# A norm's statistics and shift moved between VectorE and GpSimd, with new engine orders

## The chip, the cores and the metric

The kernel runs on one core of a Trainium2 chip. The metric is the device time of one execution, in microseconds (us). The engines are named as in the profile: PE is TensorE, DVE is VectorE, ACT is ScalarE, POOL is GpSimd and SP is SyncE, which issues DMAs.

## The reference

The input is 64 graphs of 128 nodes with 128 features (float32), and an integer adjacency of 128x128 for each. Four graph networks are applied one after the other, each followed by a residual and a norm without weights:

```
def _layernorm(x, axis=-1, eps=1e-05):
    m = jnp.mean(x, axis=axis, keepdims=True)
    v = jnp.var(x, axis=axis, keepdims=True)
    return (x - m) / jnp.sqrt(v + eps)

x = _layernorm(x + L0(x, adj))   # gated graph network, 3 layers of a GRU
x = _layernorm(x + L1(x, adj))   # attention with 4 heads of 32
x = _layernorm(x + L2(x, adj))   # attention whose score depends on the edge type 1..4
x = _layernorm(x + L3(x, adj))   # attention with one head
```

## The kernel before

The graphs are handled four at a time. Such a group is a tile of 128 nodes x 512 columns (`W`, four graphs of `P` = 128 columns). There are 16 groups; group number modulo 4 is `Z`, which chooses the buffers and the two PSUM banks `b0`, `b1` of the group.

The first half (`part_1_turns`) computes L0 for all graphs, in 48 turns and 2 more that drain. The second half (`part_2_beats`) computes L1, L2, L3 and all four norms as a software pipeline over the 16 groups: in beat number `b`, each engine goes through its hand-written list, `PE_ORDER`, `ACT_ORDER`, `DVE_ORDER` or `POOL_ORDER`. An entry `(age, name, n)` is the step `name` of stage `n` for group `b - age`. Each engine issues its list strictly in this order, and waits on semaphores where a step needs another engine's result. There are 16 + 6 beats (`OLDEST` = 6). The lists `*_EARLY` put some steps of the second half into turns of the first: among them the first norm's statistics of groups 0 to 3 (turns 36 to 44).

The steps that the prediction follows, on the engine that does each:

- Norm `n` (0 to 3) of a group. DVE `statistics` (L745): four `bn_stats` instructions, one for each graph, over 128 columns. DVE `moments` (L753, L755): a small memset and four `bn_aggr`, which make mean and variance. POOL `deviation`: `ve` = variance + eps (L479), then `rstd` = `ve` to the power -0.5 (L485). DVE `shift` (L762): `nmr` = -mean x rstd. ACT `normalise` (L570, L574): four instructions `rstd` x value + `nmr`, the result of which PE transposes.
- Heads (L1). PE `transpose` 0 (L940), ACT `copy_x` 0 (L579), PE `values` 0 (L945), ACT `copy_values` (L583) and `copy_s` (L588), PE `transpose_s` 0 (L952), ACT `high_rows` (L593), DVE `low_rows` (L778, L779) and `expand` (L784). Then for each head PE `scores` (L962 to L964), ACT `scale` (L608), DVE `maxima` (L800), PE `transpose_p` (L973, L977) and ACT `exponential` (L615), and at last PE `mix_heads` 0 to 3 (L986), DVE `inverse` 0 and `divide` 0 (L804, L809), and POOL `residual` (L499).
- Edge types (L2). Norm 1, PE `transpose` 1, ACT `copy_x` 1 and `scale_x` 0 (L600), POOL `scale_x` 1 to 3 (L489), PE `edge_scores` 0 to 3 (L1011, L1013), DVE `join` 1 to 3 (L793), ACT `leaky` (L611), DVE `maxima` 4, PE `transpose_p` 4, ACT `exponential` 4, PE `mix` 1 (L996), DVE `inverse` 1 and `divide` 1 (L804, L815).
- One head (L3). Norm 2, PE `transpose` 2, `values` 1, `transpose_s` 1, `scores` 5, `transpose_p` 5 and `mix` 2, with the steps of ACT and DVE that belong to them; then norm 3 and the store to HBM by SP.
- DVE `masks` (L770 to L772) prepares the edge types of a group; POOL `bias` (L493) adds a row to the first norm's result.

In `statistics`, the four instructions and their sources before the change are these:

```
for g in range(G):
    src = (y2_graph(it, Z, g), x3[:, Z, cols(g)], y[:, Z, cols(g)], y[:, Z, cols(g)])[n]
    last = V.bn_stats(stats[:, Z, n, g, :], src)
last.then_inc(ln_dve[Z] if n else first_stats, 1)
```

`bn_stats` writes six numbers for its input: count, mean and summed squared deviation of the even elements, and the same three of the odd ones. `bn_aggr` joins the two sets.

## Time and profile before

| | |
|---|---|
| Time, median of 3 runs | 732.82 us (732.22 to 733.55) |
| Time of the profiled execution | 733.87 us |
| Its span, first to last instruction | 732.1 us |
| PE busy | 671.2 us (92%) |
| DVE busy | 557.6 us (76%) |
| ACT busy | 496.8 us (68%) |
| POOL busy | 232.9 us (32%) |
| Mean granted PE clock | 0.965 of full speed |

The first half fills about the first 318 us and the second half the rest. The second half has a regular part, about 395 to 670 us, in which one period is one group; before it the pipeline fills and after it it drains. PE's busy time counts modelled ends of pipelined matmuls, so two matmuls in a row overlap by up to 0.16 us. Idle time of an engine matters where that engine sets the pace.

### The profile page before, as it was taken

Reading aid. Unit: us, or ns where it says so; the run is one execution under the profiler, and the core shown is the slowest. Engines: PE = TensorE matmul, PEld = TensorE weight load, DVE = VectorE, ACT = ScalarE, POOL = GpSimd, SP = SyncE. Lnnn points to the kernel's source line nnn. Section 1 sums busy time; section 2 is a strip of 40 time slices with the busy share of each in tenths; the row PEclk is TensorE's granted clock in tenths of the full one; section 3 lists DMA queues with packets and bytes.
Section 4 is the critical chain, followed back from the end, with each engine's and each line's share of the span. In section 5 each row is a group of like instructions: output and inputs, shape, how many; then the busy total and the mean of one; then the engine's idle time right before and its main releaser. Section 6 shows DMA issues by size and latency. Waiting matters only on the chain.

```text
span 732.1 us, 12185 instructions
## 1 busy us (share of the span) xinstructions
PE 671.2 (92%) x4313; PEld 569.3 (78%) x4313; DVE 557.6 (76%) x1590; ACT 496.8 (68%) x1036; POOL 232.9 (32%) x264
## 2 busy tenths in 40 slices
PE   5999999999999999958989999999999999999763
PEld 3778777878777767647889889898888988899752
DVE  5588988888888878872467888888888888877552
ACT  3576767676777687642567777877778777787542
POOL 0122222222222322211245343553435534355410
PEclk9999999999999999986899999999999999999985
DMA  5302030303030301000000101111001100000000
GB/s 126 87 0 87 1 87 0 87 2 87 1 86 1 87 1 58 1 29 1 16 2 14 30 1 30 31 30 30 4 27 30 30 16 10 7 17 15 16 14 29
DMA packets 45580, 22.48 MB, mean 31 GB/s; under 512 B 3152, under 2 KB 45520, under 8 KB 45520
## 3 DMA queue, kind: packets, MB, share of 16 engines
q1 hardware_dynamic: 44304, 21.70, 10.8%
q8 instruction: 34, 0.56, 0.3%
q14 instruction: 26, 0.21, 0.1%
q10 hardware_dynamic: 1216, 0.00, 0.1%
HBM read 17.51 MB, written 4.19 MB: 30 GB/s over the span
## 4 chain that ended last, share of the span: by engine, by line
PE 52%; DVE 22%; ACT 17%; POOL 5%; issue 3%; DMA 0%; SPq 0%; POOLq 0%; ACTq 0%; DVEq 0%
ACT x L574 6%; POOL rstd L485 4%; PE bank_a L859 3%; PE bank_b L859 3%; PE bank_a L862 3%; PE bank_a L860 3%; PE bank_b L862 3%; PE bank_b L860 3%; DVE nmr L762 2%; DVE top L800 2%; PE bank_a L866 2%; ACT score L608 2%; PE bank_a L901 2%; DVE y L815 2%; DVE stats L745 2%
## 5 line engine op out<-in xcount | busy, mean ns | idle before, releaser
L468 POOL TENSOR_TENSOR zh<-z_g,h_t 128x512 f32<-128x512 f32 x32 | 41.2, 1288 | 152.8 <-ACT z_g L553 152.8
L800 DVE TENSOR_REDUCE top<-score 128x4 fp32r<-128x512 f32 x96 | 64.8, 675 | 26.2 <-ACT score L608 25.5
L499 POOL TENSOR_TENSOR x<-x_t,x 128x512 f32<-128x512 f32 x16 | 24.8, 1548 | 147.9 <-DVE x_t L809 147.9
L485 POOL TENSOR_TENSOR rstd<-ve,minus_half 128x4 f32<-128x4 f32 x64 | 64.6, 1010 | 5.0
L541 ACT CAST h_hi<-h_t 128x512 fp32r<-128x512 f32 x32 | 19.9, 622 | 50.1 <-DVE h_t L716 50.1
L489 POOL TENSOR_TENSOR prob_t<-x_t,edge_a_c 128x512 f32<-128x512 f32 x48 | 49.2, 1040 | 10.1 <-ACT x_t L579 10.1
L468 POOL TENSOR_TENSOR zh<-z_g,x_t 128x512 f32<-128x512 f32 x16 | 20.6, 1290 | 97.3 <-ACT z_g L553 97.3
L608 ACT ACTIVATE score<-bank_a 128x512 f32<-128x512 f32 x40 | 23.7, 592 | 25.0 <-PE bank_a L964 24.9
L479 POOL TENSOR_TENSOR ve<-mv,eps 128x4 f32<-128x4 f32 x64 | 12.8, 201 | 80.7 <-DVE mv L755 80.7
L608 ACT ACTIVATE score<-bank_b 128x512 f32<-128x512 f32 x40 | 23.7, 591 | 20.7 <-PE bank_b L964 20.7
L615 ACT ACTIVATE prob_t<-bank_a 128x512 f32<-128x512 f32 x48 | 28.3, 596 | 9.9 <-PE bank_a L977 9.2
L550 ACT ACTIVATE n_g<-npre,b_ih_c 128x512 f32<-128x512 f32 x48 | 34.9, 727 | 0.0
L719 DVE TENSOR_TENSOR h_lo<-h_t,h_hi 128x512 fp32r<-128x512 f32 x32 | 22.1, 692 | 16.3 <-ACT h_hi L541 16.2
L716 DVE TENSOR_TENSOR h_t<-nzn,zh 128x512 f32<-128x512 f32 x48 | 33.2, 692 | 1.6
L986 PEld LDWEIGHTS bank_a<-fv,prob_t 128*128 128x128 f32 x256 | 33.4, 203 | 0.8 <-ACT prob_t L615 0.8
L1013 PE MATMUL bank_b<-prob_t,x_t 128*128 128x128 f32 x256 | 34.1, 284 | 0.0
L712 DVE TENSOR_TENSOR nzn<-nz_g,n_g 128x512 f32<-128x512 f32 x48 | 33.1, 689 | 0.6 <-issue 0.4
L986 PE MATMUL bank_a<-fv,prob_t 128*128 128x33 f32 x256 | 32.8, 275 | 0.7 <-ACT prob_t L615 0.7
L1013 PEld LDWEIGHTS bank_b<-prob_t,x_t 128*128 128x128 f32 x256 | 32.7, 200 | 0.2
L1013 PE MATMUL bank_a<-prob_t,x_t 128*128 128x128 f32 x256 | 32.6, 275 | 0.0
L859 PE MATMUL bank_b<-q_hi,cw_hi 128*128 128x512 f32 x72 | 31.0, 431 | 1.2 <-ACT q_hi L544 1.1
L977 PE MATMUL bank_a<-neg_ident,top 128*128 128x128 f32 x192 | 31.9, 290 | 0.0
(234 smaller groups left out, 2283.3 us busy)
## 6 DMA issues: line engine op xcount, KB each, us to landing
x_in<-in_x SPq DMA_DIRECT2D x8, 512.0 KB, 4.2
typ_in<-in_adj SPq DMA_DIRECT2D x8, 512.0 KB, 5.6
y_all<-in_x SPq DMA_DIRECT2D x8, 512.0 KB, 6.6
typ_in<-in_adj SPq DMA_DIRECT2D x16, 256.0 KB, 3.1
out_x<-score SPq DMA_DIRECT2D x16, 256.0 KB, 2.3
w_raw<-in_L_gnn_w_ih SPq DMA_DIRECT2D x1, 192.0 KB, 3.2
w_raw<-in_L_gnn_weight SPq DMA_DIRECT2D x1, 192.0 KB, 3.3
w_raw<-in_L_gnn_w_hh SPq DMA_DIRECT2D x1, 192.0 KB, 3.3
```

The source lines that it names most:

```text
L468: nc.gpsimd.tensor_tensor(zh[:, X, :], z_g[:, X, :], old[:, X, :], ALU.mult).then_inc(zh_ready[X], 1)
L485: nc.gpsimd.tensor_tensor(rstd[:, Z, n, :], ve[:, Z, n, :], minus_half[:, :], ALU.pow).then_inc(first_rstd if n == 0 else ln_pool[Z], 1)
L489: nc.gpsimd.tensor_tensor(xs_t[:, Z, n, :], x_t[:, Z, :], edge_a_c[:, n:n + 1].to_broadcast([P, W]), ALU.mult).then_inc(xs_ready[Z], 1)
L550: nc.scalar.activation(n_g[:, X, :], npre[:, X, :], ACT.Tanh, bias=b_ih_c[:, 2:3]).then_inc(n_ready[X], 1)
L574: last = nc.scalar.activation(dst, src, ACT.Identity, bias=nmr[:, Z, n, g:g + 1], scale=rstd[:, Z, n, g:g + 1])
L608: nc.scalar.activation(score[:, Z, n % H, :], b0, ACT.Prelu, alpha=SLOPE).then_inc(t_ready[Z], 1)
L800: V.tensor_reduce(top[:, Z, n, :], g4(score[:, Z, n % H, :]), AX.X, ALU.max).then_inc(top_ready[Z], 1)
L859: mm(dst, w_hi, m_hi, start=start, stop=False)
L860: mm(dst, w_lo, m_hi, start=False, stop=False)
L862: return mm(dst, w_hi, m_lo, start=False, stop=stop)
L986: last = mm(zbank(Z)[:, n // 2, m:m + C + 1], prob_t[:, Z, h, cols(n)], f1(Z, n, h), start=True, stop=True)
L1013: last = mm(b[:, cols(g)], x_t[:, Z, cols(g)], xs_t[:, Z, n, cols(g)], start=(n > 0), stop=(n > 0 or g == G - 1))
```

## The change

There are three parts.

1. `statistics` takes two `bn_stats` instructions instead of four. Each reads two graphs, interleaved element by element (`p e d -> p d e`: element 0 of the first graph, element 0 of the second, element 1 of the first, and so on), so that the even half of its result is the first graph's and the odd half the second's. Nothing is left to aggregate: `moments` (the memset and four `bn_aggr`) is gone, and with it a semaphore.
2. `deviation` on POOL now has four instructions: `ve` = summed squares / 128 + eps, by a `tensor_scalar` with two operations; `minus_mean` = -mean, by another `tensor_scalar`; `rstd` as before; and `nmr` = `minus_mean` x `rstd`. DVE's `shift` is gone. ACT's `normalise` waits for POOL instead of DVE.
3. All four engine lists of the second half are new. The steps are the same otherwise. `DVE_EARLY` loses `moments` and `shift`; the other early lists stay.

```diff
--- before.py
+++ after.py
@@ -76,43 +76,40 @@
 DVE_EARLY = [
     (8, "low_h", "pads", 0, 0), (9, "low_h", "pads", 1, 0), (10, "low_h", "pads", 0, 1), (11, "low_h",
     "pads", 1, 1), (12, "low_h", "pads", 0, 2), (13, "low_h", "pads", 1, 2), (14, "low_h", "pads", 0, 3),
-    (15, "low_h", "pads", 1, 3), (36, "low_h", "statistics", 0, 0), (36, "gate_h", "moments", 0, 0), (38,
-    "low_h", "shift", 0, 0), (38, "low_h", "statistics", 0, 1), (38, "gate_h", "moments", 0, 1), (40,
-    "low_h", "shift", 0, 1), (40, "low_h", "statistics", 0, 2), (40, "gate_h", "moments", 0, 2), (42,
-    "low_h", "shift", 0, 2), (42, "low_h", "statistics", 0, 3), (42, "gate_h", "moments", 0, 3), (44,
-    "low_h", "shift", 0, 3), (46, "low_h", "pads", 2, 0), (46, "low_h", "pads", 2, 1), (47, "low_h", "pads",
-    2, 2), (47, "low_h", "pads", 2, 3), (47, "end", "masks", 0, 0), (48, "end", "masks", 0, 1)
+    (15, "low_h", "pads", 1, 3), (36, "low_h", "statistics", 0, 0), (38, "low_h", "statistics", 0, 1), (40,
+    "low_h", "statistics", 0, 2), (42, "low_h", "statistics", 0, 3), (46, "low_h", "pads", 2, 0), (46,
+    "low_h", "pads", 2, 1), (47, "low_h", "pads", 2, 2), (47, "low_h", "pads", 2, 3), (47, "end", "masks",
+    0, 0), (48, "end", "masks", 0, 1)
 ]
 POOL_EARLY = [(37, "end", "deviation", 0, 0), (39, "end", "deviation", 0, 1), (41, "end", "deviation", 0, 2), (43, "end", "deviation", 0, 3)]
 
 
 POOL_ORDER = [
-    (3, "bias", 0), (4, "deviation", 1), (5, "deviation", 2), (4, "scale_x", 1), (4, "scale_x", 2),
-    (6, "deviation", 3), (2, "deviation", 0), (4, "scale_x", 3), (3, "residual", 0),
+    (6, "deviation", 3), (1, "deviation", 0), (3, "residual", 0), (3, "deviation", 1), (2, "bias", 0),
+    (4, "deviation", 2), (3, "scale_x", 1), (3, "scale_x", 2), (3, "scale_x", 3),
 ]
 ACT_ORDER = [
-    (4, "leaky", 4), (2, "copy_values", 0), (2, "copy_s", 0), (2, "high_rows", 0), (5, "scale", 5),
-    (4, "exponential", 4), (2, "scale", 0), (6, "normalise", 3), (2, "scale", 1), (5, "exponential", 5),
-    (2, "exponential", 0), (3, "normalise", 1), (2, "scale", 2), (2, "exponential", 1), (3, "copy_x", 1),
-    (3, "scale_x", 0), (2, "scale", 3), (2, "exponential", 2), (4, "normalise", 2), (3, "copy_edge", 0),
-    (2, "exponential", 3), (4, "copy_x", 2), (1, "normalise", 0), (4, "copy_values", 1), (4, "copy_s", 1),
-    (1, "copy_x", 0), (4, "high_rows", 1),
+    (6, "exponential", 5), (4, "copy_x", 1), (4, "scale_x", 0), (5, "normalise", 2), (4, "copy_edge", 0),
+    (3, "scale", 3), (5, "copy_x", 2), (3, "exponential", 2), (2, "copy_x", 0), (3, "exponential", 3),
+    (2, "copy_values", 0), (4, "leaky", 4), (2, "copy_s", 0), (5, "copy_values", 1), (2, "high_rows", 0),
+    (5, "copy_s", 1), (5, "high_rows", 1), (4, "exponential", 4), (6, "normalise", 3), (2, "scale", 0),
+    (1, "normalise", 0), (2, "scale", 1), (2, "exponential", 0), (5, "scale", 5), (2, "scale", 2),
+    (3, "normalise", 1), (2, "exponential", 1),
 ]
 DVE_ORDER = [
-    (3, "statistics", 1), (2, "maxima", 0), (3, "moments", 1), (4, "inverse", 1), (4, "divide", 1),
-    (3, "shift", 1), (2, "maxima", 1), (4, "statistics", 2), (4, "moments", 2), (5, "inverse", 2),
-    (2, "maxima", 2), (5, "divide", 2), (4, "shift", 2), (5, "statistics", 3), (2, "maxima", 3),
-    (5, "moments", 3), (3, "join", 1), (0, "statistics", 0), (5, "shift", 3), (1, "shift", 0), (3, "join", 2),
-    (1, "masks", 0), (3, "join", 3), (4, "low_rows", 1), (4, "expand", 1), (3, "maxima", 4), (0, "moments", 0),
-    (1, "low_rows", 0), (2, "inverse", 0), (2, "divide", 0), (1, "expand", 0), (4, "maxima", 5),
+    (6, "inverse", 2), (6, "divide", 2), (4, "join", 1), (3, "maxima", 3), (6, "statistics", 3),
+    (2, "masks", 0), (4, "join", 2), (4, "join", 3), (4, "maxima", 4), (2, "low_rows", 0), (2, "expand", 0),
+    (5, "low_rows", 1), (5, "expand", 1), (3, "inverse", 0), (3, "divide", 0), (2, "maxima", 0),
+    (4, "inverse", 1), (3, "statistics", 1), (2, "maxima", 1), (4, "divide", 1), (5, "maxima", 5),
+    (4, "statistics", 2), (2, "maxima", 2), (0, "statistics", 0),
 ]
 PE_ORDER = [
-    (3, "edge_scores", 3), (1, "transpose", 0), (4, "transpose_s", 1), (2, "mix_heads", 1), (1, "values", 0),
-    (2, "mix_heads", 2), (1, "transpose_s", 0), (2, "mix_heads", 3), (4, "scores", 5), (3, "transpose_p", 4),
-    (1, "scores", 0), (3, "mix", 1), (4, "transpose_p", 5), (1, "scores", 1), (1, "transpose_p", 0),
-    (1, "scores", 2), (4, "mix", 2), (1, "transpose_p", 1), (2, "transpose", 1), (1, "scores", 3),
-    (1, "transpose_p", 2), (2, "edge_scores", 0), (2, "edge_scores", 1), (1, "transpose_p", 3),
-    (3, "transpose", 2), (2, "edge_scores", 2), (1, "mix_heads", 0), (3, "values", 1),
+    (5, "scores", 5), (2, "scores", 2), (2, "transpose_p", 1), (2, "scores", 3), (5, "transpose_p", 5),
+    (3, "transpose", 1), (2, "transpose_p", 2), (5, "mix", 2), (3, "edge_scores", 0), (3, "edge_scores", 1),
+    (4, "transpose", 2), (3, "edge_scores", 2), (3, "edge_scores", 3), (1, "transpose", 0),
+    (2, "transpose_p", 3), (4, "values", 1), (1, "values", 0), (2, "mix_heads", 0), (2, "mix_heads", 1),
+    (1, "transpose_s", 0), (3, "transpose_p", 4), (4, "transpose_s", 1), (2, "mix_heads", 2),
+    (2, "mix_heads", 3), (1, "scores", 0), (3, "mix", 1), (1, "scores", 1), (1, "transpose_p", 0),
 ]
 OLDEST = 6
 LAG = 7
@@ -183,7 +180,6 @@
         own = sb("own", [R, W])
         c_rows = sb("c_rows", [R, 2])
         b_row = sb("b_row", [P, P])
-        eps = sb("eps", [P, G])
         minus_half = sb("minus_half", [P, G])
         tick = sb("tick", [P, 5 * NZ])
 
@@ -194,9 +190,9 @@
         typ_in = sb("typ_in", [P, NZ, W], I32)
         mask = sb("mask", [P, NZ, 2, W], BF16)
         of_type = sb("of_type", [P, NZ, K - 1, W], I16)
-        stats = sb("stats", [P, NZ, 4, G, 6])
-        mv = sb("mv", [P, NZ, 4, G, 2])
+        stats = sb("stats", [P, NZ, 4, G, 3])
         ve = sb("ve", [P, NZ, 4, G])
+        minus_mean = sb("minus_mean", [P, NZ, 4, G])
         rstd = sb("rstd", [P, NZ, 4, G])
         nmr = sb("nmr", [P, NZ, 4, G])
         top = sb("top", [P, NZ, U, G], F32R)
@@ -311,7 +307,6 @@
         masks_ready = sem("masks_ready")
         pads_set = sem("pads_set")
         first_stats = sem("first_stats")
-        first_moments = sem("first_moments")
         first_added = sem("first_added")
         first_rstd = sem("first_rstd")
         first_shift = sem("first_shift")
@@ -350,6 +345,9 @@
         def y2_graph(it, Z, g):
             return y_all[:, bass.ds(it * (NZ * W) + Z * W + g * P, P)]
 
+        def y2_set(it, Z):
+            return y_all[:, bass.ds(it * (NZ * W) + Z * W, W)]
+
         def graphs(dram, it, n):
 
             return dram[bass.ds(it * n, n), :, :].rearrange("b n d -> n b d")
@@ -453,7 +451,6 @@
             pool.wait_ge(const_pool, 1)
             nc.gpsimd.affine_select(out=ident[:, :], in_=ident[:, :], compare_op=ALU.is_equal, fill=0.0,
                                     base=0, pattern=[[-1, P]], channel_multiplier=1).then_inc(const_pool, 1)
-            nc.gpsimd.memset(eps[:, :], EPS)
             nc.gpsimd.memset(minus_half[:, :], -0.5).then_inc(const_pool, 1)
 
 
@@ -473,17 +470,19 @@
             def step(name, n, Z, it):
                 if name == "deviation":
                     if n == 0:
-                        pool.wait_ge(first_moments, sets(it, Z))
-                    else:
-                        pool.wait_ge(ln_dve[Z], at(it, 9, 3 * n - 1))
-                    nc.gpsimd.tensor_tensor(ve[:, Z, n, :], mv[:, Z, n, :, 1], eps[:, :],
-                                            ALU.add).then_inc(first_added if n == 0 else ln_pool[Z], 1)
-                    if n == 0:
-                        pool.wait_ge(first_added, sets(it, Z))
-                    else:
-                        pool.wait_ge(ln_pool[Z], at(it, 6, 2 * n - 1))
-                    nc.gpsimd.tensor_tensor(rstd[:, Z, n, :], ve[:, Z, n, :], minus_half[:, :],
-                                            ALU.pow).then_inc(first_rstd if n == 0 else ln_pool[Z], 1)
+                        pool.wait_ge(first_stats, sets(it, Z))
+                    else:
+                        pool.wait_ge(ln_dve[Z], at(it, 3, n))
+                    added = first_added if n == 0 else ln_pool[Z]
+                    nc.gpsimd.tensor_scalar(ve[:, Z, n, :], stats[:, Z, n, :, 2], 1.0 / D, EPS, ALU.mult,
+                                            ALU.add).then_inc(added, 1)
+                    nc.gpsimd.tensor_scalar(minus_mean[:, Z, n, :], stats[:, Z, n, :, 1], -1.0, None, ALU.mult)
+                    pool.wait_ge(added, sets(it, Z) if n == 0 else at(it, 9, 3 * n - 2))
+                    inverse = first_rstd if n == 0 else ln_pool[Z]
+                    nc.gpsimd.tensor_tensor(rstd[:, Z, n, :], ve[:, Z, n, :], minus_half[:, :], ALU.pow).then_inc(inverse, 1)
+                    pool.wait_ge(inverse, sets(it, Z) if n == 0 else at(it, 9, 3 * n - 1))
+                    nc.gpsimd.tensor_tensor(nmr[:, Z, n, :], minus_mean[:, Z, n, :], rstd[:, Z, n, :],
+                                            ALU.mult).then_inc(first_shift if n == 0 else ln_pool[Z], 1)
                 elif name == "scale_x":
                     pool.wait_ge(xt_copied[Z], at(it, 4, 2))
                     nc.gpsimd.tensor_tensor(xs_t[:, Z, n, :], x_t[:, Z, :], edge_a_c[:, n:n + 1].to_broadcast([P, W]),
@@ -563,7 +562,7 @@
                 b0, b1 = zbank(Z)[:, 0, :], zbank(Z)[:, 1, :]
                 if name == "normalise":
                     if n:
-                        act.wait_ge(ln_dve[Z], at(it, 9, 3 * n))
+                        act.wait_ge(ln_pool[Z], at(it, 9, 3 * n))
                     else:
                         act.wait_ge(first_shift, sets(it, Z))
 
@@ -740,27 +739,11 @@
                 elif name == "statistics":
                     if n:
                         dve.wait_ge(y_ready[Z], at(it, 4, n + 1))
-                    for g in range(G):
-                        src = (y2_graph(it, Z, g), x3[:, Z, cols(g)], y[:, Z, cols(g)], y[:, Z, cols(g)])[n]
-                        last = V.bn_stats(stats[:, Z, n, g, :], src)
+                    src = (y2_set(it, Z), x3[:, Z, :], y[:, Z, :], y[:, Z, :])[n]
+                    for pair in range(0, G, 2):
+                        both = g4(src)[:, pair:pair + 2, :].rearrange("p e d -> p d e")
+                        last = V.bn_stats(stats[:, Z, n, pair:pair + 2, :], both)
                     last.then_inc(ln_dve[Z] if n else first_stats, 1)
-                elif name == "moments":
-
-                    if n:
-                        dve.wait_ge(ln_dve[Z], at(it, 9, 3 * n - 2))
-                    else:
-                        dve.wait_ge(first_stats, sets(it, Z))
-                    V.memset(tick[:, (n + 1) * NZ + Z:(n + 1) * NZ + Z + 1], 0.0)
-                    for g in range(G):
-                        last = V.bn_aggr(mv[:, Z, n, g, :], stats[:, Z, n, g, :])
-                    last.then_inc(ln_dve[Z] if n else first_moments, 1)
-                elif name == "shift":
-                    if n:
-                        dve.wait_ge(ln_pool[Z], at(it, 6, 2 * n))
-                    else:
-                        dve.wait_ge(first_rstd, sets(it, Z))
-                    V.scalar_tensor_tensor(out=nmr[:, Z, n, :], in0=mv[:, Z, n, :, 0], scalar=-1.0, in1=rstd[:, Z, n, :],
-                                           op0=ALU.mult, op1=ALU.mult).then_inc(ln_dve[Z] if n else first_shift, 1)
                 elif name == "masks":
 
                     dve.wait_ge(typ_loaded[Z], at(it, 16, 16))

```

## Rows read from the trace of the kernel before

**Rows 1.** The page: busy us of each engine, its share of the span, instructions.
```profile
PE 671.2 (92%) x4313; PEld 569.3 (78%) x4313; DVE 557.6 (76%) x1590; ACT 496.8 (68%) x1036; POOL 232.9 (32%) x264
```

**Rows 2.** Windows: one period of the second half, busy us of each engine.
```profile
core 0: us, PE busy (x) PEld busy (x) DVE busy (x) ACT busy (x) POOL busy (x), PEclk, DMA share, GB/s
397.33:420.17 22.84, 22.00 (x175) 20.35 (x175) 18.67 (x73) 17.50 (x43) 10.67 (x13) 1.00 0.09 24
```

**Rows 3.** Timeline of PE: start, us, instruction, idle before it and its releaser.
```profile
519.96 0.66 PE L940 MATMUL bank_a<-ident,x 128*128 128x128 f32 x4 [0.39 <-ACT x L574]
...
526.63 0.38 PE L962 MATMUL bank_a<-mask,big_ident 128*128 128x512 bf16 x1 [0.33 <-DVE s_own L784]
```

**Rows 4.** Chain that ended last, one period: start, us, engine, output, line.
```profile
514.57 0.21 POOL ve L479
...
517.14 1.00 DVE nmr L762
...
518.36 1.56 ACT x L574 x4
...
527.48 0.89 PE bank_b L996 x8
528.37 0.44 PE bank_b L973 x4
528.80 0.40 PE bank_b L977 x4
529.20 0.23 PE bank_a L962
...
529.67 0.25 PE bank_a L964
```

**Rows 5.** Timelines of DVE and POOL at two places.
```profile
516.91 1.22 DVE L762 SCALAR_TENSOR_TENSOR nmr<-mv,rstd 128x4 f32<-128x4 f32 x2
...
517.08 1.04 POOL L489 TENSOR_TENSOR prob_t<-x_t,edge_a_c 128x512 f32<-128x512 f32 x1
...
239.12 1.02 POOL L485 TENSOR_TENSOR rstd<-ve,minus_half 128x4 f32<-128x4 f32 x1
...
239.43 0.42 DVE L686 TENSOR_SCALAR edges<-typ_in 128x512 fp32r<-128x512 int32 x1
```

**Rows 6.** By tile and line: duration in ns, shortest, median, longest.
```profile
L745 DVE BATCH_NORM_STATS2 stats<-y x128: 269/277/295, 372.9 to 725.4; 128x6 f32<-128x128 f32 x128
...
L755 DVE BATCH_NORM_AGGREGATE mv<-stats x256: 136/149/182, 237.8 to 725.9; 128x2 f32<-128x6 f32 x128
...
L762 DVE SCALAR_TENSOR_TENSOR nmr<-mv,rstd x64: 141/164/994, 247.7 to 727.5; 128x4 f32<-128x4 f32 x64
...
L499 POOL TENSOR_TENSOR x<-x_t,x x16: 1269/1586/1596, 345.9 to 683.1; 128x512 f32<-128x512 f32 x16
```

**Rows 7.** Timelines of POOL and DVE in the preparation.
```profile
1.30 0.10 POOL L456 MEMSET eps<- 128x4 f32 x1
...
1.77 0.20 DVE L646 TENSOR_REDUCE sel_sum<-sel 64x8 f32<-64x32 f32 x1
...
2.00 0.18 DVE L647 TENSOR_REDUCE sel_sum<-sel 64x4 f32<-64x32 f32 x1
```

**Rows 8.** Chain that ended last, in first half, fill and drain.
```profile
235.19 0.87 DVE stats L745 x4
...
346.47 0.58 PE bank_a L962
...
361.82 0.44 PE bank_b L940 x4
...
656.67 0.66 PE bank_b L940 x4
...
679.36 2.62 PE bank_b L986 x24
...
683.12 1.28 POOL x L499
```

## The prediction

> **What bounds the kernel now.** I read the page's busy times first. PE is busy 92% of the span, DVE 76%, ACT 68% and POOL 32% [rows 1], so PE sets the pace if its waits are few. The windows narrow that down: in a regular period of the second half, PE works 22.00 us of 22.84, DVE 18.67, ACT 17.50 and POOL 10.67, at the full granted clock [rows 2]. The timeline of PE shows where the remaining 0.84 us is lost: 0.39 us before `transpose` 0, which waits for ACT's `normalise`, and 0.33 us before the first `scores`, which waits for DVE's `expand` [rows 3]. An idle stretch is really some 0.16 us longer than it is shown, because a group of matmuls counts as busy to its pipelined end; behind another group it would have cost only its slot. With three or four such stretches a period has about 1.3 us in which PE could do more, and the floor of a period is about 21.5 us.
>
> The chain of waits tells why ACT is late at `transpose` 0. The path goes through `ve`, `rstd` and then `nmr`, which takes 1.00 us before ACT starts its 1.56 us of `normalise` [rows 4]. `nmr` has four numbers in each partition; alone it takes 0.141 us, and 0.994 at most [rows 6]. The timelines show the reason: this `nmr` ends at 518.13, when POOL's `scale_x` (517.08 + 1.04) ends too [rows 5]. DVE's instruction with two inputs from SBUF waits until POOL's large one is done. POOL's `rstd` does no such thing: a two-rate DVE instruction at 239.43 takes its normal 0.42 us inside an `rstd` that runs from 239.12 to 240.14 [rows 5].
>
> **The statistics.** Four instructions over 128 columns become two over 256. One takes 0.277 us from start to end [rows 6], and four in a row take 0.87 [rows 8], so the next starts 0.198 after the one before. A column costs about 1/960 us, if 128 of them are 0.133 of the 0.198 and the remainder is fixed. Two of 256 columns then take slots of 0.33, 0.66 in all against 0.79, and end 0.73 us after the start instead of 0.87. Unknown is the stride: neighbouring elements now lie 512 bytes apart. The nearest rows are two reductions of the same 32 elements, one read with a step of 32 bytes (0.20 us) and one contiguous (0.18) [rows 7]. The difference of 0.02 over 32 elements would be 0.16 for 256. So the cost of the stride lies between 0 and 0.16 for each instruction; I take 0, since the first of the two also writes twice as many results.
>
> The Trainium skill (SBUF — State Buffer, Door 1, the note on SBUF "cachelines") says that each access that crosses to another 16-byte line pays a penalty. It speaks against this change, as every element read would cross. By that rule the two slots are longer than 0.66 us, without a number for it; by the rows they are 0.66 to 0.98.
>
> **What leaves DVE.** Four `bn_aggr` of 0.149 us [rows 6] in pipelined slots take about 0.45 us with their memset, and `nmr` takes 0.14 to 0.99. Over four norms a period sheds 1.8 + 4 x 0.38 + 0.5 = 3.8 us of 18.67. DVE is not the bound, so this alone is worth nothing; it makes room in its list, and it shortens the latency of each norm.
>
> **What POOL gets.** Two `tensor_scalar` and one multiplication of four numbers. The trace has no such `tensor_scalar`. The nearest below is a POOL memset of the same shape, 0.10 us [rows 7]; the nearest above is `ve` as it was, 0.21 [rows 4]. I take 0.20 for each. A `deviation` then lasts 0.07 (semaphore) + 0.21 + 0.20 + 1.02 + 0.07 + 0.20 = 1.77 us, against about 1.3 before. POOL grows by 1.9 us to 12.6 in a period of about 22: not a bound, but `deviation` stands ahead of `bias` and `scale_x` in its queue. From the start of `statistics` to ACT a norm needs 0.73 + 1.77 = 2.5 us instead of 0.87 + 0.45 + 1.3 + 0.17 + gaps = 2.9, and it never again waits 0.85 us for POOL's large instruction. It also waits for DVE's queue once instead of three times.
>
> **The new lists.** PE's work is the same, so the period can only change by waits. I laid the new lists beside each other with the slots that the chain shows: `scores` 0.71 (529.20 to 529.92), `transpose_p` 0.44 + 0.40, `mix` 0.89 [rows 4]. The hardest piece is from the last `mix_heads` of a group to its `transpose` 1. PE has between them `scores` 0, `mix` 1, `scores` 1, `transpose_p` 0, `scores` 5, `scores` 2, `transpose_p` 1, `scores` 3 and `transpose_p` 5: 5 x 0.71 + 0.89 + 3 x 0.84 = 6.96 us. In that time the other engines do: matmul's end 0.16, `inverse` and `divide` and the handover 1.14 (679.36 + 2.62 to 683.12), `residual` 1.28 [rows 8], statistics 0.75, `deviation` 1.77, `normalise` 1.65 with handovers 0.07: 6.82 us. It fits with 0.14 to spare. `residual` had 1.59 in the middle of its cases and 1.27 when alone [rows 6]; before, `expand` ran beside it, in the new DVE list `expand` stands ahead of `divide` 0. If it stayed at 1.59, PE would wait 0.2.
>
> The other places are as tight. `copy_s` ends about when `transpose_s` 1 is due, `scale` 0 about 0.1 before `scores` 1, `exponential` 1 about when `transpose_p` 2 is due. `expand` 0, which costs PE 0.33 now, has 0.9 to spare. `transpose` 0 has a whole beat of slack, since the first `normalise` now comes 10 us ahead of it. `masks`, which needs both DVE ports, falls into a stretch where POOL has only small instructions. I allow 0.2 us for the tight places: a period of 21.7 us. SP's list is unchanged; `scale` 2 waits for the store that follows `normalise` 3 of the group four earlier, and by the lists the distance between the two steps on ACT is as long as before, so I expect no new wait there.
>
> **The sum**, against the profiled span of 732.1. `transpose` 0 of the third group is at 361.82 and that of the sixteenth at 656.67 [rows 8]: 13 intervals, 294.85 us, 22.68 on average.
> First half: statistics are on the path at one or two of four places, -0.5.
> Fill: the first `scores` of the second group starts at 346.47 after a wait for `expand` behind `divide` 0 [rows 8]. In the new list `values` 0 comes ahead of `mix_heads`, and `expand` ahead of `divide`, so I have it 2 us earlier; the faster norm 1 gives another 0.5: -2.5.
> Intervals: the first has three steps of old groups fewer (`scores` 5, `transpose_p` 5, `mix` 2) and no `values` 1, about 19.6; twelve at 21.7 make 260.4; together 280.0 instead of 294.85: -14.9.
> Drain: from `transpose` 0 of the last group to its last `mix_heads` at 681.98 there are 25.3 us [rows 8]; the new list puts more between them, about 27.4. Three norms on the last chain are 0.4 shorter each, and its other waits about even out: +1.
> The sum is -16.9, a span near 715. The profiled execution took 733.87 and the median of the three runs was 732.82; from the median I get 716.
>
> **The rivals.**
> (a) The tight places give way: each of three costs PE 0.2 us more, or stride and small POOL instructions come out at the upper bounds (2 x 0.16 and 3 x 0.1). The period is 22.2 and the time 722. For it: margins of 0.14 and less; against it: these are different places, and a wait at one relieves the next.
> (b) All margins hold and the period reaches the floor, 21.3 to 21.5: 711 to 713.
> (c) The change does what it says, but the new lists wait as much as the old ones somewhere I did not see; the period stays at 22.7. Only the fill is gained: 729 to 733. For it: the old list, too, has its waits where one long instruction was in the way.
> (d) Slower, by one mechanism: the interleaved read. If each element paid a few cycles, one `bn_stats` of 256 columns would take about 1.13 us instead of 0.33. It is on the tight piece at norm 1, two in a row: +1.6 us in each of 13 periods, 21 us, and the time would be 737. It decides from 1.3 us a period on, when two `bn_stats` take more than about 2 us. That line-crossing penalty is the one of the page on SBUF in the Trainium skill. Against it: the step of 32 bytes [rows 7] costs hardly anything.
>
> **How the numbers follow.** My forecast (715 to 718) with its near neighbours has 0.6, (a) 0.15, (b) 0.12, (c) 0.05, (d) 0.08. The range from 709 to 725 takes in (a) and (b) and leaves out (c) and (d) and a little at each end. What lies within 0.2% (731.4 to 734.3) can't be told from no change; part of (c) is there: 0.04. Faster 0.87, slower 0.09.
>
> **What would show it.** In the changed profile: a period near 21.7 us between two `transpose` 0, with PE busy about 21.5 of it; no idle of PE before `transpose` 0 or `scores` 0, and at most small waits before `transpose` 1; `bn_stats` with 256 columns near 0.41 us; `residual` near 1.27; DVE near 15 us a period and POOL near 12.6; `rstd` still 1.0. I am wrong if `bn_stats` lasts over 0.8 us, if a `tensor_scalar` of POOL lasts far over 0.2, or if PE waits more than 0.5 us at any place of the period.

## The result, and the profile after

The changed kernel took 705.81 us (median of 4 runs, 704.10 to 706.94), the kernel before 733.18 beside it: a ratio of 0.9616 [0.9578, 0.9654], 3.8% faster, where I had forecast 716 and a range down to 709. Its span is 704.2 us in an execution of 705.91.

The page of the changed kernel, and a window over one regular period of its second half, are to be laid beside [rows 1, 2]:

```profile
PE 655.5 (93%) x4282; PEld 560.4 (80%) x4313; DVE 515.4 (73%) x1078; ACT 498.9 (71%) x1036; POOL 260.5 (37%) x391
```
```profile
475.78:497.17 21.39, 21.33 (x173) 20.16 (x175) 15.89 (x41) 17.69 (x43) 12.34 (x22) 1.00 0.09 26
```

PE has 0.06 us of shown idle left in a period, where it had 0.84. DVE lost 2.8 us, where I had forecast 3.8, and POOL gained 1.7, forecast 1.9. Four of the instructions that changed, by tile and line (the columns are those of [rows 6]):

```profile
L477 POOL TENSOR_SCALAR ve<-stats x64: 194/195/294, 236.6 to 698.0; 128x4 f32<-128x4 f32 x64
L479 POOL TENSOR_SCALAR minus_mean<-stats x64: 228/228/579, 236.9 to 698.3; 128x4 f32<-128x4 f32 x64
L745 DVE BATCH_NORM_STATS2 stats<-y x64: 402/421/439, 364.5 to 697.5; 128x6 f32<-128x256 f32 x64
L484 POOL TENSOR_TENSOR nmr<-minus_mean,rstd x64: 198/202/517, 238.3 to 699.6; 128x4 f32<-128x4 f32 x64
```

The interleaved `bn_stats` takes 0.421 us. My estimate for a contiguous one of 256 columns was 0.41 (0.277 + 0.133; no run has one), so by that estimate the stride costs some 0.01.

**Where the 27.9 us went.** The span is cut at four landmarks that both traces have: the first and the last `h_t` that DVE writes in the first half (30.12 and 321.77 before; 27.71 and 319.05 after), and `transpose` 0 of the third and of the sixteenth group (361.65 and 656.67; 352.69 and 629.55, in the timelines of PE).

| stretch | before | after | change | forecast |
|---|---|---|---|---|
| start to first `h_t` | 30.12 | 27.71 | -2.4 | 0 |
| to last `h_t` (first half) | 291.65 | 291.34 | -0.3 | -0.5 |
| to `transpose` 0 of the third group (fill) | 39.88 | 33.64 | -6.2 | -2.5 |
| 13 intervals | 295.02 | 276.86 | -18.2 | -14.9 |
| `transpose` 0 of the sixteenth group to the end | 75.43 | 74.65 | -0.8 | +1 |
| sum | 732.1 | 704.2 | -27.9 | -16.9 |

### The profile page after: what moved, and what is told of

It reads as the page before. It is cut to its first block, busy times and chain, and to the rows that moved or that the text cites. A ratio compares the mean times of both kernels' runs of the same rounds, so it can differ in the third digit from the quotient of the medians.

```text
span 704.2 us, 11769 instructions
## 1 busy us (share of the span) xinstructions
PE 655.5 (93%) x4282; PEld 560.4 (80%) x4313; DVE 515.4 (73%) x1078; ACT 498.9 (71%) x1036; POOL 260.5 (37%) x391
## 4 chain that ended last, share of the span: by engine, by line
PE 76%; DVE 11%; ACT 7%; issue 2%; POOL 2%; DMA 0%; SPq 0%; DVEq 0%; ACTq 0%; POOLq 0%
PE bank_b L996 4%; PE bank_a L996 4%; PE bank_a L969 4%; PE bank_a L842 4%; PE bank_b L969 3%; PE bank_a L845 3%; PE bank_a L843 3%; PE bank_b L842 3%; PE bank_b L845 3%; PE bank_b L843 3%; PE bank_a L956 3%; PE bank_b L956 3%; PE bank_a L960 2%; PE bank_b L960 2%; ACT x L573 2%
## 5 line engine op out<-in xcount | busy, mean ns | idle before, releaser
L482 POOL TENSOR_TENSOR rstd<-ve,minus_half 128x4 f32<-128x4 f32 x64 | 68.0, 1062 | 0.0
L498 POOL TENSOR_TENSOR x<-x_t,x 128x512 f32<-128x512 f32 x16 | 20.5, 1279 | 110.8 <-DVE x_t L792 110.8
L477 POOL TENSOR_SCALAR ve<-stats 128x4 f32<-128x4 f32 x64 | 13.6, 212 | 69.8 <-DVE stats L745 67.3
L960 PE MATMUL bank_a<-neg_ident,top 128*128 128x128 f32 x192 | 31.7, 288 | 1.9 <-DVE top L783 1.9
L614 ACT ACTIVATE prob_t<-bank_b 128x512 f32<-128x512 f32 x48 | 27.9, 586 | 7.2 <-PE bank_b L960 7.2
L614 ACT ACTIVATE prob_t<-bank_a 128x512 f32<-128x512 f32 x48 | 27.9, 587 | 6.0 <-PE bank_a L960 6.0
L996 PE MATMUL bank_b<-prob_t,x_t 128*128 128x128 f32 x256 | 31.6, 277 | 0.4
L956 PE MATMUL bank_a<-ident,score 128*128 128x128 f32 x192 | 30.4, 283 | 1.6 <-ACT prob_t L614 0.8
L956 PE MATMUL bank_b<-ident,score 128*128 128x128 f32 x192 | 29.7, 278 | 2.0 <-ACT score L607 1.4
L960 PE MATMUL bank_b<-neg_ident,top 128*128 128x128 f32 x192 | 31.3, 285 | 0.1
L996 PEld LDWEIGHTS bank_b<-prob_t,x_t 128*128 128x128 f32 x256 | 31.1, 195 | 0.4
```

The source lines that it names most:

```text
L482: nc.gpsimd.tensor_tensor(rstd[:, Z, n, :], ve[:, Z, n, :], minus_half[:, :], ALU.pow).then_inc(inverse, 1)
L614: nc.scalar.activation(prob_t[:, Z, n % H, :], b1, ACT.Exp).then_inc(p_ready[Z], 1)
L956: mm(b1[:, cols(g)], score[:, Z, n % H, cols(g)], ident[:, :], start=(g == 0), stop=False, is_transpose=True)
L960: last = mm(b1[:, cols(g)], top[:, Z, n, g:g + 1].to_broadcast([P, P]), neg_ident[:, :], start=False, stop=(g == G - 1))
L996: last = mm(b[:, cols(g)], x_t[:, Z, cols(g)], xs_t[:, Z, n, cols(g)], start=(n > 0), stop=(n > 0 or g == G - 1))
```

## The experiments

There are twelve kernels, in three groups. The kernel before had medians of 733.2, 734.2 and 733.5 beside them. The period given for each is the distance between `values` 0 of two neighbouring groups in the regular part; it is 22.78 in the kernel before and 21.39 in the changed one.

**The changed kernel again**, with no edit.

> The changed kernel once more, as a control for the start. In the two profiles so far the first new state of the first half (the first h_t) is written at 30.12 us before and at 27.71 after, although the change touches only a memset ahead of it; the granted PE clock rose earlier. If that is chance of the run, this profile may show either value, between 27 and 31; if the change makes it, 27.7 again. Time by either: 704 to 708 us, the later landmarks shifted by the same amount.

708.46 us, 0.9659 [0.9623, 0.9694]. The period is 21.40 again, and the fill and the end are the same within 0.2 us. But its first `h_t` comes at 31.03 instead of 27.71. Over all kernels of this study that landmark lies between 26.0 and 31.0. The same kernel gave two values 3.3 us apart, so the -2.4 us at the start can't be put down to the change.

**The new lists with the old norm**: before.py with the new lists, and `moments` and `shift` put in.

```diff
-DVE_ORDER = (before)
+    (6, "inverse", 2), (6, "divide", 2), (5, "shift", 2), (4, "join", 1), ...
+    (3, "statistics", 1), (3, "moments", 1), (2, "maxima", 1), (4, "divide", 1), (3, "shift", 1), ...
```

> The norm as before (four statistics, moments and shift on DVE), with the new lists for all engines, moments right behind the statistics and shift where its result is next due. Theory A (the lists fit only because the norm's chain got shorter): the chain at norm 1 grows by 0.14 + 0.45 + 0.1, and shift now stands beside POOL's bias (1.28 us), which follows deviation 1 directly and blocks it; the period grows from 21.4 to 22.6 or 23, the time is 722 to 730. Theory B (the lists alone bring the gain): period 21.4 to 21.6, 705 to 710.

764.88 us, 1.0422 [1.0376, 1.0467], a period of 24.76: both are above what I had expected. The timelines of DVE, POOL and PE tell that this was partly my placing of `shift` 2 behind `divide` 2:

```profile
496.89 1.13 DVE L817 SCALAR_TENSOR_TENSOR y<-bank_a,rden,x 128x128 f32<-128x128 f32 x4
497.93 0.67 DVE L764 SCALAR_TENSOR_TENSOR nmr<-mv,rstd 128x4 f32<-128x4 f32 x1
...
495.55 3.04 POOL L491 TENSOR_TENSOR prob_t<-x_t,edge_a_c 128x512 f32<-128x512 f32 x3
...
500.34 0.66 PE L942 MATMUL bank_a<-ident,x 128*128 128x128 f32 x4 [1.71 <-ACT x L576]
```

`nmr` comes after `divide` and then ends at 498.60, when POOL's row of `scale_x` does (498.59), and PE stands idle for 1.71 us. So I ran it again with the **shift first**:

```diff
-    (6, "inverse", 2), (6, "divide", 2), (5, "shift", 2), ...
+    (5, "shift", 2), (6, "inverse", 2), (6, "divide", 2), ...
```

> The same as the run with the new lists alone, but shift 2 stands at the head of DVE's list instead of behind divide 2, where it made normalise 2 wait for the mix 2 of another group. Theory A1 (the 24.8 us a period of that run came mostly from this place): the period falls to 22.8 to 23.3 and the time to 728 to 736. Theory A2 (it came from the longer chain and from nmr being blocked by POOL's bias, wherever shift stands): the period stays above 24, the time above 750.

734.73 us, 1.0014 [0.9994, 1.0034]: no change. The period is 22.77, as in the kernel before. `nmr` of norm 1 takes 1.12 us beside POOL's `bias` (481.75 + 1.12 and 481.58 + 1.28), `maxima` behind it is late too, and PE waits 0.64 and 0.42 at two neighbouring places. The lists alone are worth nothing in the regular part. They shorten the fill by 6.3 us (33.59 instead of 39.88, by the landmarks of the table above) and lose about as much at the end: 79.6 us from `values` 0 of the last group, 73.9 in the kernel before.

**The new norm with the old lists**: after.py with before's lists, without their `moments` and `shift`.

> The new norm (two interleaved statistics, shift on POOL) with the lists of before, moments and shift struck out of them. Theory A: the wait before transpose 0 (0.55 a period), which came from the blocked nmr, is gone, the wait before scores 0 (0.49) stays, as do the short ones; period 22.2, time 722 to 726. Theory B: nothing, 730 to 734. A third theory (the norm alone brings most of the gain): 708 to 715.

724.33 us, 0.9874 [0.9830, 0.9918], a period of 22.20. The norm alone takes 0.6 us from a period; the old wait for `expand` stands, in the timeline of PE:

```profile
479.29 0.38 PE L945 MATMUL bank_b<-mask,big_ident 128*128 128x512 bf16 x1 [0.33 <-DVE s_own L767]
```

**Four statistics**: after.py, but with four `bn_stats` over one graph each, the memset and four `bn_aggr`, all still ahead of POOL's four instructions.

```diff
-                    for pair in range(0, G, 2):
-                        both = g4(src)[:, pair:pair + 2, :].rearrange("p e d -> p d e")
-                        last = V.bn_stats(stats[:, Z, n, pair:pair + 2, :], both)
+                    for g in range(G):
+                        last = V.bn_stats(stats[:, Z, n, g, :], g4(src)[:, g, :])
...
+                    for g in range(G):
+                        last = V.bn_aggr(mv[:, Z, n, g, :], stats[:, Z, n, g, :])
```

> The changed kernel with four contiguous statistics and four aggregations again, in one DVE step; POOL still makes the shift, from mean and variance. The results are the same. The norm's chain grows by 0.1 and 0.49 us, to about 0.6. Theory E (the chain from mix_heads to transpose 1 sets the period, with no slack left): the period grows by 0.5 to 0.6 to 22.0, the time to 712 to 716. Theory F (PE's own work sets it and the chain has the 0.14 us of slack that I worked out, and DVE has room): period 21.8 or less, time below 712.

723.66 us, 0.9845 [0.9811, 0.9878], a period of 21.92. The period is what I had expected of a chain without slack, but the time is 8 us above the range that I had derived from it. Of the 17.7 us between this profiled span (721.9) and the changed kernel's, 9.2 lie in the intervals between `values` 0, 3.6 behind the last of them, 3.2 at the start and 1.7 in the first half.

**The shift on DVE**: after.py with `nmr` made by one instruction of DVE again, and no `minus_mean`; DVE's lists get their `shift` back.

```diff
-                    nc.gpsimd.tensor_scalar(minus_mean[:, Z, n, :], stats[:, Z, n, :, 1], -1.0, None, ALU.mult)
-                    nc.gpsimd.tensor_tensor(nmr[:, Z, n, :], minus_mean[:, Z, n, :], rstd[:, Z, n, :], ALU.mult)
+                    V.scalar_tensor_tensor(out=nmr[:, Z, n, :], in0=stats[:, Z, n, :, 1], scalar=-1.0,
+                                           in1=rstd[:, Z, n, :], op0=ALU.mult, op1=ALU.mult)
```

> The changed kernel with only nmr moved back to DVE; minus_mean falls away on POOL. Without contention the chain at norm 1 would be 0.2 shorter (no minus_mean) and nmr as long, and the time 704 to 708. Theory G (POOL's large instructions block it): right behind rstd of norm 1 stands bias with 1.28 us, so that this nmr takes about 1.0 to 1.3 us, the period is 22.1 to 22.5 and the time 714 to 721.

721.79 us, 0.9833 [0.9806, 0.9861], a period of 22.18, as expected if POOL blocks `nmr`; the time is just above the 721 of that expectation. Its timelines of DVE and POOL show the mechanism of [rows 5] with `bias` in place of `scale_x`; both end within 0.02 us of each other:

```profile
521.76 0.86 DVE L752 SCALAR_TENSOR_TENSOR nmr<-stats,rstd 128x4 f32<-128x4 f32 x1
...
521.32 1.28 POOL L492 TENSOR_TENSOR x<-x,b_row 128x512 f32<-128x512 f32 x1
```

**A longer chain**: after.py with two more copies of `minus_mean`, which nothing uses, ahead of `rstd`.

```diff
+                    for k in range(2):
+                        nc.gpsimd.tensor_scalar(spare[:, k, Z, n, :], stats[:, Z, n, :, 1], -1.0, None, ALU.mult)
```

> The changed kernel with two more tensor_scalar of POOL in each norm, ahead of rstd, whose results nobody reads: some 0.4 us more in the chain of each norm and nothing on PE, ACT and DVE. Theory E (no slack): the period grows by about 0.4 to 21.8, the time to 710 to 713. Theory F (0.14 us of slack): the period grows by 0.25 or less, the time to 709 at most.

715.71 us, 0.9758 [0.9727, 0.9790], a period of 21.77: the period of the expectation without slack, and a time 3 us above it. Each of the two occupies POOL for 0.19 us, and the period is 0.38 longer. The whole delay arrives, so norm 1's chain has no slack in the changed kernel. POOL's timeline, and PE's at `transpose` 1 of another period:

```profile
516.56 0.23 POOL L480 TENSOR_SCALAR minus_mean<-stats 128x4 f32<-128x4 f32 x1
516.75 0.41 POOL L482 TENSOR_SCALAR spare<-stats 128x4 f32<-128x4 f32 x2
517.13 1.04 POOL L485 TENSOR_TENSOR rstd<-ve,minus_half 128x4 f32<-128x4 f32 x1
...
475.58 0.64 PE L963 MATMUL bank_a<-neg_ident,top 128*128 128x128 f32 x4
476.64 0.55 PE L926 MATMUL bank_b<-ident,x 128*128 128x128 f32 x3 [0.42 <-ACT x L576]
```

**A shorter chain**: after.py with `minus_mean` made by DVE, right behind `bn_stats` and beside POOL's `rstd`.

```diff
-                    nc.gpsimd.tensor_scalar(minus_mean[:, Z, n, :], stats[:, Z, n, :, 1], -1.0, None, ALU.mult)
...
+                    V.tensor_scalar(minus_mean[:, Z, n, :], stats[:, Z, n, :, 1], -1.0, None,
+                                    ALU.mult).then_inc(ln_dve[Z] if n else first_mean, 1)
```

> The changed kernel with minus_mean made by DVE right behind its statistics, beside POOL's ve and rstd. The chain of the norm is 0.2 shorter. Theory E (chain sets the period, PE idles 0.2 at transpose 1): the period falls from 21.4 to 21.2, the time to 702 to 705. If PE's own work were the limit: 705 to 708.

704.51 us, 0.9613 [0.9588, 0.9638], a period of 21.21. The window over one period has PE busy all of it:

```profile
459.56:480.76 21.20, 21.20 (x176) 20.15 (x175) 16.58 (x45) 17.56 (x42) 11.44 (x18) 1.00 0.09 26
```

That is PE's own work but for some 0.1 us: `transpose` 1 (L933) still has a slot, from its start to the next step's, of 0.57 where the other two transposes have 0.44. The period is 0.18 shorter, but the whole can't be told from the changed kernel, as the two intervals overlap: from `values` 0 of the last group to the end it takes 75.0 us, the changed kernel 72.4.

**A fill kept busy.** At two places of the first group's fill, PE gets idle matmuls (12 and 8 of 128x512, into a bank that nobody reads), once in the kernel before (with 3 more at two further places) and once in the changed one.

```diff
+                    if n == 0 and Z == 0 and not later(it):
+                        pe.wait_ge(masks_ready, 1)
+                        keep_busy(bank[0][:, 3, :], 12)
```

> The kernel before, with 26 idle matmuls that write a free PSUM bank while PE waits at the passage to the second half (12, 8, 3 and 3 of them). The results are the same. Theory C (the fill gained 4 us more than forecast because PE kept its full clock there, where I had used the half-clock durations of before): the granted clock from 320 to 350 us rises from about 0.6 to near 1.0, the third group's transpose 0 comes 4 to 7 us earlier, and the time is 726 to 729; the period stays at 22.8. Theory D (the fill gained by its order alone): the clock may rise, but the landmark moves by less than 1 us, and the time is 732 to 734.

728.19 us, 0.9911 [0.9877, 0.9946]. The windows of this kernel, where the last columns are the granted clock, the DMA share and GB/s:

```profile
325.00:330.00 5.00, 4.74 (x32) 3.31 (x31) 1.75 (x3) 2.88 (x5) 0.00 (x0) 1.00 0.00 0
330.00:335.00 5.00, 4.83 (x39) 4.14 (x39) 0.00 (x0) 1.85 (x5) 0.00 (x0) 1.00 0.00 0
335.00:340.00 5.00, 2.45 (x11) 1.58 (x12) 2.84 (x10) 0.96 (x2) 2.71 (x2) 0.69 0.00 0
340.00:345.00 5.00, 4.96 (x22) 4.17 (x22) 1.73 (x8) 2.49 (x6) 1.31 (x3) 0.63 0.00 0
```

And the same stretch of the kernel before, with no such matmuls, up to where the second group's first `scores` waits [rows 8]:

```profile
325.00:330.00 5.00, 3.82 (x12) 2.66 (x13) 1.29 (x3) 1.75 (x4) 0.00 (x0) 0.50 0.00 0
330.00:335.00 5.00, 4.92 (x26) 4.06 (x25) 1.38 (x3) 2.39 (x4) 0.00 (x0) 0.70 0.00 0
335.00:340.00 5.00, 3.54 (x30) 3.29 (x30) 0.43 (x1) 1.67 (x3) 0.00 (x0) 0.98 0.01 3
340.00:345.00 5.00, 4.71 (x23) 4.58 (x22) 0.67 (x3) 1.14 (x4) 0.00 (x0) 0.50 0.00 0
```

The regular period stays at 22.79, and the first three intervals between `values` 0 shrink from 66.4 to 61.4 us. So 5 us of the old fill were the clock's: idle matmuls can save time only by it, and 0.50 is 1.2 GHz instead of 2.4. Later, from 335 to 345, the clock fell again, to 0.69 and 0.63.

In the changed kernel, with the same edit as the one shown:

> The changed kernel with 20 idle matmuls (12 and 8) at the passage to the second half, while PE waits. The results are the same. Theory C (PE's clock sets a part of the fill): the first three intervals between values 0, 59.6 us together now, shrink by 2 to 4 us, the time is 702 to 705. Theory D (the new order has taken all there was): less than 1 us, 705 to 708.

705.05 us, 0.9613 [0.9577, 0.9650]. The clock is 1.00 from 315 to 340, and the first interval is 15.5 us instead of 18.6; the rest is as in the changed kernel, but the first `h_t` of this execution came at 30.07, so little of the 3.1 us is seen in the total. The time can't be told from the changed kernel's; the gain is read from the profile.

**A start kept busy**: 11 idle matmuls ahead of the wait for the weights.

```diff
+            pe.wait_ge(const_pool, 3)
+            for _ in range(11):
+                mm(bank[1][:, 3, 0:P], ident[:, :], ident[:, :], start=True, stop=True)
             pe.wait_ge(weights_in, 16 * 5)
-            pe.wait_ge(const_pool, 3)
```

> The changed kernel with 11 idle float32 matmuls ahead of the wait for the weights, when PE has nothing to do. The results are the same. The first h_t stood at 26.5 to 31.0 us in the profiles so far, whichever the kernel. If PE's clock at the start makes this scatter (theory C at the start), it comes at 23 to 26 us, the time falls by 3 to 5 us to 701 to 704, and the runs agree better. If the scatter is from DMA, nothing changes.

702.96 us, 0.9593 [0.9566, 0.9621]. The first `h_t` is at 26.02, the earliest of all, and the end is as in the changed kernel. Its first three intervals between `values` 0 are 58.0 us together instead of 59.6; why is not shown. The intervals of the time overlap with those of the changed kernel, so a gain of 1 to 3 us is likely and not shown.

**All together**: `minus_mean` on DVE, and idle matmuls in start, fill and drain. Those of the drain stand ahead of the last group's steps:

```diff
+            IDLE = {("transpose", 1): 4, ("transpose", 2): 6, ("values", 1): 2, ("transpose_s", 1): 3,
+                    ("scores", 5): 6, ("transpose_p", 5): 2, ("mix", 2): 2}
```

> All of it together: the idle matmuls at the start and in the fill, some 19 more in the drain of the last group (bank b1 of a finished group), and minus_mean on DVE. If the parts add up (3 to 5 at the start, 2 to 4 in the fill, 2 to 4 in the drain, 2.5 in the period): 692 to 698 us. If keeping PE busy in the drain gains nothing: 696 to 700.

698.46 us (695.78 to 700.10), 0.9526 [0.9497, 0.9555]: faster than both kernels, and 0.5 us above what I had expected if the parts add up. The period is 21.22, the first interval 15.48, and from the last `values` 0 to the end it takes 69.6 us. In the last 20 us of its span the clock is 0.84; in the last 22 us of the changed kernel it was 0.57.

## Why the prediction was wrong

The mechanism of the regular part held: the period is 21.39 with PE busy 21.33 of it, nothing idles before `transpose` 0 and `scores` 0, `transpose` 1 waits for 0.16 us, `residual` has 1.28 and `rstd` 1.04. One sign came out otherwise: DVE has 15.9 us a period and not about 15; no term of the sum rests on it.

The time left the range because three terms of the sum were too small in the same direction: the fill by 3.7 us, the intervals by 3.1 and the drain by 1.8. The start's 2.4 came on top by chance. Had the fill alone been as forecast, the time would have been 709.5, inside the range; had the intervals, 708.9, just outside; had the start, 708.2, outside too. So the fill is the step that failed first, and the floor of the period the second.

**The second failed step: "the floor of a period is about 21.5 us", and so the period of 21.7.** The floor is 21.2 at most, the period of the kernel with the shorter chain. The 13 intervals took 276.9 us instead of the 280.0 forecast: twelve of 21.39 instead of 21.7 give -3.7, and the first took 20.2 instead of 19.6. (The table has 3.3, as its first landmark is 0.17 ahead of the 361.82 of the chain.) The 0.2 us for tight places was right: 21.39 less 21.20 is 0.19.

I could have read 21.2 from the trace of before. I took the busy time and allowed 0.16 us for three or four stretches. The right unit is the slot, from one start to the next. A PE wait of up to 0.16 us is not shown as idle at all, as the modelled end of the group ahead covers it, and a gap of a few hundredths behind that end is not printed. The timeline of before shows one such place behind `transpose_p`, and one with a shown wait:

```profile
397.71 0.64 PE L977 MATMUL bank_b<-neg_ident,top 128*128 128x128 f32 x4
398.38 0.39 PE L1011 MATMUL bank_b<-mask,big_ident 128*128 128x512 bf16 x1
...
411.64 0.64 PE L977 MATMUL bank_b<-neg_ident,top 128*128 128x128 f32 x4
412.57 0.38 PE L962 MATMUL bank_a<-mask,big_ident 128*128 128x512 bf16 x1 [0.30 <-DVE s_own L784]
```

Where nothing waits, the slot of this L977 is 0.48 us (401.23 less 400.75 in the same period). Here it is 0.67, with no idle shown, and 0.93 with 0.30 shown: waits of 0.19 and 0.45. Summed over the period of [rows 2] against the slots of the kernel with the shorter chain, the six places have 0.19, 0.55, 0.22, 0.22, 0.45 and 0.07, together 1.70; 22.84 less 21.20 is 1.64. There were six stretches, not three or four, and four of them show no idle.

**"It fits with 0.14 to spare."** It did not quite: `transpose` 1 waits for 0.16 us. The timeline of PE in the changed kernel, once without and once with the wait behind L960:

```profile
490.14 0.64 PE L960 MATMUL bank_a<-neg_ident,top 128*128 128x128 f32 x4
490.63 0.39 PE L945 MATMUL bank_a<-mask,big_ident 128*128 128x512 bf16 x1
...
493.93 0.64 PE L960 MATMUL bank_a<-neg_ident,top 128*128 128x128 f32 x4
494.57 0.66 PE L923 MATMUL bank_b<-ident,x 128*128 128x128 f32 x4
```

The slot is 0.49 first and 0.64 then. The chain of the other engines, from the timelines of POOL, DVE and ACT:

```profile
488.89 1.28 POOL L498 TENSOR_TENSOR x<-x_t,x 128x512 f32<-128x512 f32 x1 [5.12 <-DVE x_t L792]
...
490.20 0.77 DVE L745 BATCH_NORM_STATS2 stats<-x 128x6 f32<-128x256 f32 x2 [0.39 <-POOL x L498]
...
491.05 0.19 POOL L477 TENSOR_SCALAR ve<-stats 128x4 f32<-128x4 f32 x1 [0.89 <-DVE stats L745]
491.32 0.23 POOL L479 TENSOR_SCALAR minus_mean<-stats 128x4 f32<-128x4 f32 x1
491.52 1.04 POOL L482 TENSOR_TENSOR rstd<-ve,minus_half 128x4 f32<-128x4 f32 x1
492.63 0.20 POOL L484 TENSOR_TENSOR nmr<-minus_mean,rstd 128x4 f32<-128x4 f32 x1
...
492.87 1.65 ACT L573 ACTIVATE x<-x,nmr,rstd 128x128 f32<-128x128 f32 x4
```

The matmuls of `mix_heads` leave PE at 487.54, and `transpose` 1 starts at 494.57: the chain takes 7.03 us, 6.82 forecast (`deviation` 1.86 instead of 1.77, the rest in handovers), and PE's own slots in between are 6.87, 6.96 forecast. The experiments on this chain confirm it with the rows of PE: behind L960 or its like, the kernel with the longer chain has a slot of 1.06 (a wait of 0.57), the one with four statistics 1.21 (0.72), that with the shorter chain 0.50 (none). The waits over the changed kernel's, +0.41 and +0.56, come close to the longer periods, +0.38 and +0.53.

**The first failed step, "Fill: -2.5"**: it was -6.2. The direction was right: the second group's first `scores` is ahead of the chain through `divide` and `expand`. But I sized the order too small, and I counted the durations of before as fixed, which depend on the clock. Before, the chain of waits had this between the last `prob_t` and that `scores`; after, this:

```profile
337.66 1.97 PE bank_a L986 x16
339.64 1.72 PE bank_a L945 x8
341.35 1.55 PE bank_a L986 x8
343.17 1.56 PE bank_a L986 x8
345.04 0.69 DVE x_t L809
345.73 0.60 DVE s_own L784
```
```profile
334.23 1.01 PE bank_a L928 x8
335.24 1.71 PE bank_a L969 x16
...
337.09 1.71 PE bank_a L969 x16
338.89 0.58 PE bank_a L946
```

The same matmuls (`values` 0 and `mix_heads`) took 6.80 us before and 4.43 after. The `scores` comes 24.70 us after the last `h_t` before and 19.84 after: 4.9 us gained, 2 of them forecast; these matmuls alone make 2.4 of it. The windows of the changed kernel over its stretch:

```profile
327.00:332.00 5.00, 4.91 (x26) 4.06 (x26) 1.39 (x3) 2.58 (x5) 0.00 (x0) 0.70 0.02 3
332.00:337.00 5.00, 4.22 (x40) 4.11 (x38) 0.67 (x1) 2.45 (x6) 0.00 (x0) 1.00 0.00 0
```

In both kernels PE was busy for 4.9 of 5 us ahead of the full clock (330 to 335 before, 327 to 332 after). Before, it was then busy for 3.54 of 5 us, and the clock of the next five was 0.50, with a part of these matmuls in them. After, it was busy for 4.22, and they were nearly done by then.

How much is the order's and how much the clock's can be read from the two filled kernels, by the same landmarks. Their `transpose` 0 of the third group, in the timelines of PE (the old lists first), comes behind a last `h_t` at 318.18 and 321.36:

```profile
353.07 0.60 PE L944 MATMUL bank_b<-ident,x 128*128 128x128 f32 x4
...
351.95 0.60 PE L927 MATMUL bank_b<-ident,x 128*128 128x128 f32 x4
```

| last `h_t` to `transpose` 0 of the third group | as it is | fill kept busy |
|---|---|---|
| before | 39.88 | 34.89 |
| changed | 33.64 | 30.59 |

With PE kept busy in both, the change is still worth 4.3 us, where I had 2.5. So of the 3.7 us too little, about 1.8 are the order's own and about 1.9 came with the clock. The split is rough, as the clock is not full to the end of the stretch in either filled kernel. The new norm, to which I had given 0.5 here, brought 0.1: with the old lists and the new norm the stretch takes 39.81, with the new lists and the old norm (shift first) 33.59.

**"Drain: +1"**: -0.8. The first term was about right: from `transpose` 0 of the last group to the end of its last `mix_heads` it takes 27.8 us, 27.4 forecast. The rest of the drain got 3.3 us shorter instead of 1.2. By the chains of waits the three norms give 0.8 of it, from the start of the first `bn_stats` to `normalise`. From `transpose` 1 to the `divide` of `mix` 1 it takes 12.8 us instead of 14.8, and from `transpose` 2 to the last `divide` 13.0 instead of 14.0. In the last of these stretches the granted clock is higher (0.57 from 684 to 691 after, 0.50 from 711 to 718 before); for the other the cause stays open.

**The rest.** POOL's small instructions have 0.195, 0.228 and 0.202 us against 0.20 each; `rstd` 1.04; `residual` 1.28 in all cases; `transpose` 0 and `scores` 0 without idle. The first half gave -0.3 of -0.5.

**The rivals.** (a) is out: the tight places took 0.19 us together. (b) had the right period, 21.3 to 21.5, and was the nearest; its 711 to 713 had the same too small terms for fill and drain. (c) is what happens to the lists alone: with the old norm they keep the period of 22.77. The norm alone, with the old lists, has 22.20. Together they are worth 1.4 us a period, more than the 0.6 and 0.0 that they give singly. The lists put norm 1's chain against 6.87 us of PE's work, and only the short norm comes within 0.16 us of fitting there. (d) is refuted: an interleaved `bn_stats` takes 0.421 us, not 1.13.

The Trainium skill (SBUF — State Buffer, Door 1) names a penalty for each access that crosses to another 16-byte line. Here every element read crosses one, and VectorE's `bn_stats` takes 0.421 us against the estimate of 0.41 without a penalty; the measurement decides.

## What to carry to other kernels

Work out the floor of a pipelined period from slots (start to start) of the engine that bounds it, each compared with the shortest slot of the same step, since short waits hide in modelled ends. A step of four numbers can cost over a microsecond by the engine that it runs on; move it beside the instruction that makes its input, and only then tighten the order around it. In fill and drain, treat PE's durations as depending on how idle the order leaves it, and give a term there a range of its own.

## What the runs showed of the hardware

- Reading fp32 with a step of 512 bytes (two graphs interleaved) costs `bn_stats` hardly anything: 0.421 us for 256 elements, against 0.41 estimated for contiguous ones from the 0.277 us of 128. No run reads 256 contiguous ones.
- A DVE instruction with two SBUF inputs of four numbers ends together with POOL's large one beside it: `nmr` up to 1.231 us in the kernel with the new lists and old norm, 1.237 with the shift on DVE, 0.141 at best in the kernel before [rows 6]. In the four kernels in which DVE makes `nmr`, 98 of its 256 instructions take over 0.3 us, and each of these ends within 0.04 us of a POOL instruction of 128x512. The Trainium skill (GPSIMD Engine Reference, Key points) has the shared interfaces, and contention with VectorE instructions of two SBUF inputs; the traces agree.
- Small instructions of POOL are delayed in turn while DVE runs `masks`: in the timelines of the changed kernel `minus_mean` takes 0.58 us there instead of 0.23, and `rstd` 1.17 instead of 1.04. All 12 `minus_mean` that run beside `masks` take over 0.3 us, and 1 of the other 52.

```profile
479.82 0.29 POOL L477 TENSOR_SCALAR ve<-stats 128x4 f32<-128x4 f32 x1 [2.15 <-DVE stats L745]
480.19 0.58 POOL L479 TENSOR_SCALAR minus_mean<-stats 128x4 f32<-128x4 f32 x1
480.45 1.17 POOL L482 TENSOR_TENSOR rstd<-ve,minus_half 128x4 f32<-128x4 f32 x1
...
479.64 1.09 DVE L753 TENSOR_SCALAR of_type<-typ_in 128x512 int16<-128x512 int32 x3
```
